# One addition of a softplus moves from VectorE to GpSimd, with its max(x, 0) made by ScalarE

## The edit

VectorE's second instruction of the softplus is taken out. ScalarE writes max(x, 0) over x, right behind its "less". GpSimd adds `tl` to it in an instruction of its own, ahead of the addition that makes delta. One semaphore is new: `sp_r`.

```
@@ softplus on VectorE
                         V.scalar_tensor_tensor(out=tl, in0=tl, scalar=3e-8, in1=tl, op0=ALU.is_gt, op1=ALU.mult)\
                             .then_inc(sp_s, 1)
-                        dve.wait_ge(sp_s, g + 1)
-                        dve.wait_ge(pre_ev, evacuated((LG, g, NDI // 2 - 1)))
-                        V.scalar_tensor_tensor(out=dl[g % 2], in0=dl[g % 2], scalar=0.0, in1=tl,
-                                               op0=ALU.max, op1=ALU.add).then_inc(sp_sum, 1)
@@ soft on ScalarE, "less"
                             nc.scalar.activation(tt, tt, ACT.Copy, bias=-1.0).then_inc(sp_t, 1)
+                            nc.scalar.activation(dl[g % 2], dl[g % 2], ACT.Relu).then_inc(sp_r, 1)
@@ softplus on GpSimd, "delta"
+                            pool.wait_ge(sp_r, g + 1)
+                            pool.wait_ge(sp_s, g + 1)
+                            nc.gpsimd.tensor_tensor(x, x, tl, ALU.add).then_inc(sp_sum, 1)
                             pool.wait_ge(sp_sum, g + 1)
                             pool.wait_ge(sp_c, g + 1)
                             nc.gpsimd.tensor_tensor(x, x, e, ALU.add).then_inc(delta, 1)
```

More of the change, by code:

```diff
@@ L834, in build @@
                 "bit_in pre_mm pre_ev conv_op conv_done silu_u silu_z bc_out bc_b0 bc_b1 sp_e "
-                "sp_1 sp_ln sp_t sp_c sp_s sp_sum delta du_done dA_done dbu scanned inj_a inj_e inj_h injected zeroed c_bc "
+                "sp_1 sp_ln sp_t sp_c sp_s sp_r sp_sum delta du_done dA_done dbu scanned inj_a inj_e inj_h injected zeroed c_bc "
                 "cm sig gated out_mm out_ev xn_mm xn_ev c_part",
@@ L849, in build @@
                 (bit_in, pre_mm, pre_ev, conv_op, conv_done, silu_u, silu_z, bc_out, bc_b0, bc_b1, sp_e,
-                 sp_1, sp_ln, sp_t, sp_c, sp_s, sp_sum, delta, du_done, dA_done, dbu, scanned, inj_a, inj_e, inj_h, injected, zeroed, c_bc,
+                 sp_1, sp_ln, sp_t, sp_c, sp_s, sp_r, sp_sum, delta, du_done, dA_done, dbu, scanned, inj_a, inj_e, inj_h, injected, zeroed, c_bc,
                  cm, sig, gated, out_mm, out_ev, xn_mm, xn_ev, c_part) = ms_
@@ L1150, in softplus @@
                             .then_inc(sp_s, 1)
[L1151 to L1154, removed]
                     def scan(m):
```

## The program it belongs to

```
u     = silu(conv(x @ in_w.T) + conv_b)            # 512 channels
delta = softplus(dt @ dt_w.T + dt_b)               # the step sizes
dA    = exp(delta * A);  dBu = delta * B * u       # 16 states for each channel
h     = dA * h + dBu                               # scan over time
y     = sum over the states of h * C,  + u * D
out   = (y * silu(z)) @ out_w.T
```

## Baseline

| | |
|---|---|
| median of three runs | 7578.1 us |
| the profiled execution, its own time | 7576.42 us |
| its span, first to last instruction | 7575.1 us |
| busy: TensorE, VectorE, ScalarE, GpSimd | 78%, 79%, 41%, 54% of the span |
| mean granted TensorE clock | 0.906 of full speed |
| the largest groups | L1745 GpSimd 2403.2 us, L1168 VectorE 2331.5 us, L1385 TensorE 2130.4 us |

### One profiled run, no edit

The page is one execution under the profiler, slowest core; times in us unless marked ns, Lnnn a source line. Parts: engine busy times, 40 slices in busy tenths (PEclk is TensorE's granted clock), DMA queues, the critical chain, the costliest instruction groups (busy, mean ns, idle before and its releaser), DMA issues. The chain is left out here.

```text
span 7575.1 us, 60706 instructions
## 1 busy us (share of the span) xinstructions
PE 5908.1 (78%) x18700; PEld 3314.6 (44%) x18700; DVE 6011.3 (79%) x6824; ACT 3143.6 (41%) x6327; POOL 4080.9 (54%) x3066
## 2 busy tenths in 40 slices
PE   6878778787797877878778887787877888778876
PEld 4434355343553435534355343543435444444443
DVE  6489964999649996499964998659986599865997
ACT  1156511665116641266412664126641266313663
POOL 3177640875418754187541875428744287443774
PEclk8889998899898998989989999899998999989999
DMA  2010010101101011000110101101011010110101
GB/s 83 16 37 31 28 45 15 40 31 42 35 14 34 34 39 35 14 34 34 39 36 13 37 31 39 43 10 35 31 37 43 14 34 31 37 40 17 34 33 35
DMA packets 214702, 248.63 MB, mean 33 GB/s; under 512 B 144010, under 2 KB 171570, under 8 KB 208436
## 3 DMA queue, kind: packets, MB, share of 16 engines
q1 hardware_dynamic: 214324, 244.17, 9.9%
HBM read 224.11 MB, written 20.03 MB: 32 GB/s over the span
## 5 line engine op out<-in xcount | busy, mean ns | idle before, releaser
L1745 POOL TENSOR_TENSOR wk<-wk 128x1024 f32<-128x1024 f32 x1024 | 2403.2, 2357 | 9.3
L1168 DVE TENSOR_TENSOR_SCAN wk<-ps,wk 128x1024 f32<-128x1024 f32 x1024 | 2331.5, 2277 | 59.5 <-POOL wk L1745 59.5
L1644 ACT ACTIVATE ps<-wk,Aneg 128x255 f32<-128x255 f32 x4096 | 1704.3, 462 | 1535.8 <-DVE wk L1168 1524.0
L1385 PE MATMUL ps<-wk,ident 128*128 128x512 f32 x4096 | 2130.4, 646 | 52.7 <-DVE wk L1185 52.7
L428 POOL TENSOR_SCALAR rstd<-mv 128x4 f32<-128x4 f32 x146 | 35.8, 245 | 2403.4 <-DVE mv L421 2312.2
L1177 DVE TENSOR_TENSOR wk<-wk,ps 128x1024 f32<-128x1024 f32 x1024 | 1221.3, 1193 | 10.4 <-PE ps L1375 4.0
L1375 PE MATMUL ps<-wk,sel 112*128 112x256 bf16 x1024 | 299.7, 293 | 1008.8 <-DVE wk L1177 977.9
L1385 PEld LDWEIGHTS ps<-wk,ident 128*128 128x128 f32 x4096 | 759.4, 206 | 640.8 <-issue 618.2
L1375 PEld LDWEIGHTS ps<-wk,sel 112*128 112x128 bf16 x1024 | 99.8, 98 | 1395.5 <-DVE wk L1177 1312.2
L534 POOL TENSOR_TENSOR wk<-wk 128x4096 f32<-128x4096 f32 x64 | 529.8, 8283 | 298.9 <-ACT wk L656 298.9
L1326 PE MATMUL ps<-xnp,inT 128*128 128x256 f32 (+1 forms) x2048 | 592.9, 419 | 23.4 <-ACT xnp L481 9.3
(11 more groups left out here) (183 smaller groups left out, 7824.3 us busy)
## 6 DMA issues: line engine op xcount, KB each, us to landing
wk<-bc_scr SPq DMA_DIRECT2D x256, 512.0 KB, 3.6
wk<-in_wgT SPq DMA_DIRECT2D x8, 1536.0 KB, 6.7
wk<-in_wuT SPq DMA_DIRECT2D x8, 1536.0 KB, 9.6
wk<-in_wdn SPq DMA_DIRECT2D x8, 1536.0 KB, 6.5
wk<-in_x SPq DMA_DIRECT2D x18, 512.0 KB, 4.3
o_scr<-wk SPq DMA_DIRECT2D x64, 128.0 KB, 3.0
wk<-o_scr SPq DMA_DIRECT2D x32, 256.0 KB, 3.5
wk<-wf_scr SPq DMA_DIRECT2D x8, 1024.0 KB, 4.8
```

What stands on the lines that cost most here:

```text
L1168: V.tensor_tensor_scan(h, in_time(d, flat(decay(m))), h, 0.0, ALU.mult, ALU.add).then_inc(scanned, 1)
L1385: mm = nc.tensor.matmul(bank(j), ident[:], hc[m % RC][:, 2 * j:2 * j + 2, :].rearrange("p e t -> p (e t)"), start=(n == 0), stop=(n == DS ...
L1644: nc.scalar.activation(decay(m)[:, e, rest(d)], dl[g % 2][:, e, rest(d)], ACT.Exp, scale=Aneg[:, d, e, n:n + 1]).then_inc(dA_done, 1)
L1745: nc.gpsimd.tensor_tensor(hb[n], du[g % 2], col(Bb[j % 2][:, n % NB, :]) .broadcast_to([P, NDI, MC]), ALU.mult).then_inc(dbu, 1)
```

## Expected

It took VectorE to bound the scan units and GpSimd's chain the start of each scan stage. Terms -60.0 + 7.2 + 10.7 = -42.1 us gave a median of 7536 us, range 7519 to 7550.

## On the chip

New time over old: 0.9938, so faster.

The changed kernel takes 7531.91 us (median of six runs, 7531.41 to 7532.43 us), the kernel before 7578.35 us beside it (7577.55 to 7579.55 us): 46.4 us less, ratio 0.9938 with a 95% interval of 0.9928 to 0.9949. Forecast were 7536 us and 42 us less. Its profiled execution has a span of 7530.7 us, 44.4 less than the span in the earlier trace rows.

What follows compares the result with a forecast made beforehand.

Steps and rivals of the forecast that it cites:

- VectorE sets the pace in the units, and its instruction is worth 1.25 us: Scan-stage units: VectorE is the bound; without L1153 the next scan starts 1.25 us earlier.
- 48 x 1.25 = 60.0 us: Units 1 to 6: 48 softpluses in eight turns each gain 1.25 us, 60.0 us less.
- Relu hidden: Units 1 to 6: ScalarE's extra Relu takes 1.04 us inside its idle time and costs nothing.
- GpSimd's addition hidden in units 1 to 6, by the wait for L1153 and 15 us of slack: GpSimd's new 2.35 us addition is covered by its 2.42 us wait; 2.45 of 14.8 us slack used.
- Unit 6: +7.2 us: Softplus 7, in unit 6: longer GpSimd chain delays L446 and L452, losing 0.9 us a turn, 7.2 us more.
- Rival A: Unit 6: L446 finds other gaps and softplus 7 gains its 1.25 us too; 7519 us, chance 0.10.
- The start: +10.7 us: Softplus 0, on GpSimd's path: first scan of each scan stage comes 1.34 us later, 10.7 us more.
- Nothing elsewhere: Outside the units and the start: no term was given, so no change was implied.
- Rival C: Units 1 to 6: GpSimd's new addition holds VectorE up in each unit; slower, 7657 us, chance 0.04.
- Rival B: Units 1 to 6: another engine, TensorE, takes back half the gain, 30 us; 7566 us, chance 0.07.

Runs made afterwards that it cites:

- e6: Changed kernel with a second VectorE instruction of L1153's form, leaving tl unchanged, put back behind L1149: 7606.48 us.
- e9: Changed kernel with idle TensorE matmuls of zeros added at steps 9 to 13 of units 0 to 5: 7551.93 us.
- e10: Kernel before the change with the same idle TensorE products as e9 in units 0 to 5: 7622.12 us.
- e1: Changed kernel with the softplus of unit 0 as before, so VectorE adds max(x, 0) there: 7525.81 us.
- e4: Kernel before with ScalarE's Relu added behind less; L1153 waits for it, GpSimd does nothing more: 7579.22 us.
- e3: Kernel before with one more GpSimd addition (of zeros) between lost and delta in each softplus: 7688.37 us.
- e5: Changed kernel with only softplus 7 (made in unit 6) as before: 7523.99 us.
- e2: Changed kernel with apply0 (L446, L452) of unit 6 moved from step 12 to right behind stats0 at step 10: 7507.18 us.
- e7: Kernel before with apply0 of unit 6 moved right behind stats0 at step 10: 7573.06 us.

## Afterwards

### Why the prediction was right

- **VectorE sets the pace in the units, and its instruction is worth 1.25 us.** Right. The row after shows 1.42 us from L1149 to the scan for 2.67; e6 puts such an instruction back and with it all of the time of units 0 to 5; e9 and e10 give 50.2 us for the 40 units 1 to 5.
- **48 x 1.25 = 60.0 us.** The term was mis-sized: 53.1 us measured. The step that was off is "TensorE idled 4.84 us for L1177 in this step, now 3.6. It does not become the bound here." It doesn't in that step, but two steps later. In unit 3 of the changed kernel TensorE, after its 3.59 us of idling, makes L1381 and L1322 at about half speed, and VectorE waits for the piece of the convolution:

```profile
656.65 0.39 PE L1371 MATMUL ps<-wk,sel 112*128 112x256 bf16 x1 [3.59 <-DVE wk L1173]
656.84 3.62 PE L1381 MATMUL ps<-wk,ident 128*128 128x512 f32 x4
660.25 1.89 PE L1322 MATMUL ps<-xnp,inT 128*128 128x259 f32 x4
...
662.09 1.88 PE L1381 MATMUL ps<-wk,ident 128*128 128x512 f32 x4
...
662.18 0.54 DVE L1134 TENSOR_SCALAR wk<-ps,convw,convb 128x256 f32<-128x256 f32 x1 [0.26 <-PE ps L1322]
```

  L1381 takes 3.62 us here and 1.88 five microseconds later: 1.2 and 2.4 GHz. Units 1 to 5 of the changed kernel take 64.37, 64.56, 65.21, 64.36 and 64.76 us in the second turn, where the kernel before had 65.60, 65.60, 66.10, 65.81 and 65.60. (Unit 3 is 0.5 us longer than the others without any such wait, as in these numbers of the kernel before.) VectorE waits in other units than before, and in more of them. That this wait and with it the lower clock is what is missing is shown by e9 and e10 for units 1 to 5, where it is gone. In e1 the same wait stands in all of these units (the row under e10), which accounts for its 6.9 us. Why TensorE is at the lower level longer in one unit than in the next is open: in unit 4 of the first turn of the changed kernel it has the same 3.59 us of idling behind it and makes L1381 in 1.88 us.
- **Relu hidden.** Right: 1.04 us, no table load, e4 shows no cost.
- **GpSimd's addition hidden in units 1 to 6, by the wait for L1153 and 15 us of slack.** Right, with a condition that e3 shows: it is free because it doesn't meet a two-input instruction of VectorE.
- **Unit 6: +7.2 us.** Measured +6.7; L452 at 3.75 us, forecast 3.8. e5 takes it away and e2 shows the mechanism. Rival A (the unit keeps its gain) fell. By the rule of the Trainium skill (SBUF — State Buffer, "Who interferes with whom") VectorE's two-input instruction and a GpSimd instruction that reads SBUF would never overlap. The traces agree within some tenths of a us, both ways: VectorE waits (5.99 us against 1.67 for L446), and GpSimd's addition in e3 takes 2.75 us against 2.02.
- **The start: +10.7 us.** Measured +9.8: the addition (L1681) starts at 409.12 us, 0.05 before the recorded end of L1677, where I had put it 0.08 behind, and 8 x 0.13 are 1.0 us. e1 takes it away.
- **Nothing elsewhere.** The prediction put this at nothing without a word. It was wrong by 7.8 us, and this made up for the 6.9 missing in the units: that the total came out so close is in part luck. The kernel before and the changed one in the same stretch, 350 to 375 us behind the last gate product of the second turn, where the next scan stage is prepared:

```profile
2233.02:2258.02 25.00, 24.57 (x103) 21.17 (x104) 12.13 (x25) 2.45 (x5) 0.00 (x0) 0.90 0.00 0
```
```profile
2220.30:2245.30 25.00, 24.53 (x113) 21.52 (x114) 14.15 (x29) 2.49 (x5) 0.00 (x0) 1.00 0.00 1
```

  TensorE is busy in nearly all of it, and has a clock of 0.90 in one and 1.00 in the other. The whole way from the last gate product of one turn to L1149 of the next does the same work each time, and even in one execution it has more than one length. In e4 it alternates between 396.0 and 391.9 us; in the changed kernel it is 392.2 or 392.3 us six times of seven and 397.7 once, and the granted clock goes with it. Two such ways of e4 and two of the changed kernel, columns as in the earlier trace rows:

```profile
948.39:1344.40 396.01, 330.95 (x1152) 211.03 (x1150) 219.98 (x415) 66.36 (x124) 108.73 (x71) 0.90 0.11 32
1885.47:2277.39 391.92, 325.54 (x1152) 208.25 (x1150) 219.91 (x415) 66.36 (x124) 108.74 (x71) 0.92 0.11 32
```
```profile
3727.21:4124.93 397.72, 330.73 (x1152) 211.35 (x1150) 220.05 (x415) 66.35 (x124) 108.69 (x71) 0.90 0.11 31
4662.34:5054.55 392.21, 326.12 (x1152) 208.82 (x1150) 219.93 (x414) 66.34 (x123) 108.71 (x71) 0.92 0.11 32
```

  VectorE, ScalarE and GpSimd are busy for the same time in both lengths, TensorE for about 5 us more at the lower clock. The seven ways add up to 2761.9 us before and 2751.0 after: more than the 7.8 us lies here. Over the fourteen kernels "other" lies between 3700.7 and 3736.1 us, though the same instructions are in it. That all of this spread is the clock was not tried by an experiment, and what sets the clock of a turn stays open.
- **Rival C (the addition holds the scans up)** fell: the scans' mean is 2.280 us for 2.277. Rival B had a grain of truth: TensorE took back 7 us, not 30.

### What to carry to other kernels

When VectorE sets the pace and hardly waits, an instruction taken from it is worth about its spacing in the timeline, even if two others with nearly three times its length together replace it on other engines, as long as they fall into waits and one looks at each place where the moved chain itself is the path (here the start of each scan stage). Count what the longer chain on GpSimd will meet: VectorE's instructions with two SBUF inputs, or L438's kind, wait for it one by one. Look as well at how much lead TensorE had in the steps that get shorter: it took back 7 us here. The parts of a change can be taken one place at a time: kept where it gains, undone at the two places where it costs, and with one neighbour moved (which is worth 22.8 us in unit 6 without the change, e7), it gave 83 us (7496.88 against 7579.9) instead of 46.

### What the runs showed of the hardware

- VectorE's instructions with two SBUF inputs wait beside GpSimd's, up to one GpSimd instruction each: L446 5.99 us for four, 1.67 when GpSimd does small work; L1153 2.80 for 1.22. L438, one SBUF tensor input and SBUF output, shows it as well: 3.87 against 2.20 us for its four, all of it in the first, which took 2.08 instead of 0.40 (e2). Scans with an input from PSUM don't: 2.280 us in the mean, most of them beside GpSimd.
- GpSimd waits for VectorE too: the addition of e3 took 2.75 us behind a two-input instruction of 1024 elements and 2.02 behind one of 256.
- The part of the turns that no experiment touched took 3700.7 to 3736.1 us; one stretch in it, with TensorE busy nearly throughout, had a granted clock of 0.90 or 1.00, and the way between two scan stages took 391.9 us at 0.92 and 396.0 at 0.90 in the same execution of e4. Effects under 10 us in this kernel should be read from the stage that was edited, not from the total.
